# Attention transfers regrouped: values in two halves, other loads in smaller parts at other steps

## The diff under test

Four things change, all in the first stage; PE's, DVE's and POOL's instructions stay as they are, in the same order.

- `values_in(b)` becomes `values_in(b, u)`: 4 transfers of 64 KB for each half of the queries, with a semaphore for each half. The first half of batch b + 1 waits for `times_v(b, 0)` only; the second is issued after `scores(b + 1, 1)`, ahead of `spread_q(b + 2)`.
- On SP `load_x(b + 3)` goes ahead of `values_out(b + 1)` and waits for `keep_k(b + 1)`; `modulation(b + 1)` goes behind the first half of the values, and waits for `scaled_h(b + 2)`.
- The zeroing is done in 13 parts of 3 or 4 tiles: one before the batches, then two in each of batches 1 to 6, at the two `exponent` steps. In batch 0 there is none.
- `load_second` goes in halves (352 KB), of which the second weights' two are issued at the two `exponent` steps of batch 0; `load_first` in quarters (352 KB), one in each of batches 1 to 4, behind `keep_k`.

```diff
-ZEROED = B
+ZEROED = 2 * (B - 2) + 1
+FIRST_PARTS = 4
...
-            def values_in(b):
+            def values_in(b, u):
                 wait(sp, v_w, 16 * (b + 1))
-                wait(sp, z_p, U * b)
+                wait(sp, z_p, U * (b - 1) + u + 1)
                 for o in range(G):
-                    rows = vd[b % 2, :, OC * o:OC * (o + 1)]
-                    sp.dma_start(vbd[KB * o:KB * (o + 1), :, o, :],
-                                 bass.AP(rows.tensor, rows.offset, [[D, KB], [QB * D, N // QB], [1, OC]])).then_inc(v_e, 16)
+                    rows = vd[b % 2, u * BL * QB:, OC * o:OC * (o + 1)]
+                    sp.dma_start(vbd[KB * o:KB * (o + 1), BL * u:BL * (u + 1), o, :],
+                                 bass.AP(rows.tensor, rows.offset, [[D, KB], [QB * D, BL], [1, OC]])).then_inc(v_e[u], 16)
 
             def modulation(b):
                 wait(sp, l2_h, b - 1)
                 wait(sp, mod_ld, 16 * b)
+                if 0 < b < B - 1:
+                    sp.wait_ge(hT_s, b + 2)
...
             for b in range(B):
+                if b > 0:
+                    wait(sp, s_p, U * b + 2)
+                    values_in(b, 1)
                 if b + 1 < B:
                     spread_q(b + 1)
+                if b + 3 < B:
+                    wait(sp, k_s, b + 2)
+                    load_x(b + 3)
                 if b + 1 < B:
                     values_out(b + 1)
-                if b + 3 < B:
-                    load_x(b + 3)
-                if b + 1 < B:
+                    values_in(b + 1, 0)
                     modulation(b + 1)
-                    values_in(b + 1)
...
             def load_first(k):
-                n = STAGE // 2
+                n = STAGE // FIRST_PARTS
...
                 exponent(it, 0)
                 if it == 0:
-                    load_second(1)
-                if it + 1 < ZEROED:
-                    zero(it + 1)
+                    load_second(1, 0)
+                elif after:
+                    zero(2 * it - 1)
                 if after:
                     keep_k(it + 1)
+                if it == 1:
+                    act.wait_ge(mod_p, 3)
+                if 1 <= it <= FIRST_PARTS:
+                    load_first(it - 1)
                 for i in PIECES[it][1:]:
                     piece(i)
                 exponent(it, 1)
-                if it == 1:
-                    act.wait_ge(mod_p, 3)
-                if it in (1, 2):
-                    load_first(it - 1)
+                if it == 0:
+                    load_second(1, 1)
+                elif after:
+                    zero(2 * it)
...
                 wait(pe, pt_s, n + 1)
-                wait(pe, v_e, 16 * G * (it + 1))
+                wait(pe, v_e[u], 16 * G * (it + 1))
```

More of the change, by code:

```diff
@@ L324, in build @@
             "mod_p", "mod_r", "g_sgn", "g_abs", "g_fin", "modT_p", "modT_s", "mod_st", "mod_ld", "ld_gb"))
-        pads, v_z, q_e, v_w, v_e, pb_s = (sem(n) for n in ("pads", "v_z", "q_e", "v_w", "v_e", "pb_s"))
+        pads, v_z, q_e, v_w, pb_s = (sem(n) for n in ("pads", "v_z", "q_e", "v_w", "pb_s"))
+        v_e = [sem(f"v_e{u}") for u in range(U)]
         ln_st, ln_mv, ln_ve, ln_rs, ln_xn = (sem("ln_" + n) for n in ("st", "mv", "ve", "rs", "xn"))
@@ L379, in values_out @@
                 wait(sp, v_s, b + 1)
-                wait(sp, v_e, 16 * G * (b - 1))
+                for u in range(U):
+                    wait(sp, v_e[u], 16 * G * (b - 1))
                 sp.dma_start(vd[b % 2, WIN:WIN + N].rearrange("(u p) d -> p u d", p=P), vS[:, :, :]).then_inc(v_w, 16)
-            def values_in(b):
+            def values_in(b, u):
                 wait(sp, v_w, 16 * (b + 1))
-                wait(sp, z_p, U * b)
+                wait(sp, z_p, U * (b - 1) + u + 1)
                 for o in range(G):
-                    rows = vd[b % 2, :, OC * o:OC * (o + 1)]
-                    sp.dma_start(vbd[KB * o:KB * (o + 1), :, o, :],
-                                 bass.AP(rows.tensor, rows.offset, [[D, KB], [QB * D, N // QB], [1, OC]])).then_inc(v_e, 16)
+                    rows = vd[b % 2, u * BL * QB:, OC * o:OC * (o + 1)]
+                    sp.dma_start(vbd[KB * o:KB * (o + 1), BL * u:BL * (u + 1), o, :],
+                                 bass.AP(rows.tensor, rows.offset, [[D, KB], [QB * D, BL], [1, OC]])).then_inc(v_e[u], 16)
             def modulation(b):
@@ L401, in _ @@
             sp.dma_start(moddram, modrow[:, :]).then_inc(mod_st, 16)
-            values_in(0)
+            for u in range(U):
+                values_in(0, u)
             load_x(2)
@@ L621, in zero, with load_second @@
                 act.dma_start(hslots_t[:, a:z], zeros[:, :].unsqueeze(1).to_broadcast([P, z - a, D])).then_inc(row_z, 16)
-            def load_second(k):
-                act.dma_start(w2_came[k], w2T[:, k].rearrange("p e d -> p (e d)")).then_inc(ld_w2[k], 16)
+            def load_second(k, i):
+                n = E * D // 2
+                act.dma_start(w2_came[k][:, i * n:(i + 1) * n],
+                              w2T[:, k].rearrange("p e d -> p (e d)")[:, i * n:(i + 1) * n]).then_inc(ld_w2[k], 16)
             def load_first(k):
-                n = STAGE // 2
+                n = STAGE // FIRST_PARTS
                 act.dma_start(staged[:, k * n:(k + 1) * n], w13T[:, k * n:(k + 1) * n]).then_inc(ld_ew, 16)
@@ L637, in piece @@
                     k, j = divmod(i - C - 1, E * D // PIECE)
-                    act.wait_ge(ld_w2[k], 16)
+                    act.wait_ge(ld_w2[k], 32)
                     at = slice(j * PIECE, (j + 1) * PIECE)
@@ L679, in _ @@
             act.dma_start(sw2_came, sw2T.rearrange("p f d -> p (f d)")).then_inc(ld_sw, 16)
-            load_second(0)
+            load_second(0, 0)
+            load_second(0, 1)
             zero(0)
@@ L1491, in _ @@
             pe.wait_ge(su_m, SK * AHEAD)
-            pe.wait_ge(ld_ew, 32)
+            pe.wait_ge(ld_ew, 16 * FIRST_PARTS)
             pe.wait_ge(ld_late, 16)
```

## The program it belongs to

```python
mod = (_silu(c) @ wmod).reshape(8, 6, 1, -1)
sa, ca, ga, sb, cb, gb = (mod[:, i] for i in range(6))
ga = (2 * (ga >= 0) - 1) * jnp.maximum(jnp.abs(ga), 0.25)   # gb alike
h = _layernorm(x) * (1 + ca) + sa
q, k, v = (h @ qkv_w.T).reshape(8, 256, 3, 32, 8).transpose(2, 0, 3, 1, 4)
attn = einsum('bhnd,bhmd->bhnm', q, k) * hd ** -0.5
attn = softmax(where(m != 0.0, attn * m, -inf))             # m: the local window
x = x + ga * (einsum('bhnm,bhmd->bhnd', attn, v) as [8,256,256] @ proj_w.T + proj_b)
h = _layernorm(x) * (1 + cb) + sb
scores = sigmoid(h @ gate_w.T)                              # top 2 of 16, weights made to sum to 1
x = x + gb * (shared_mlp(h) + sum over the two experts of weight * mlp_e(h))
```

## Baseline

| what | us |
|---|---|
| three runs | 431.46, 431.33, 429.45 (median 431.33) |
| the profiled execution, its own time | 430.57 |
| its span, first to last instruction | 428.8 |
| PE busy in the span | 369.1 (86%) |
| DVE busy | 295.1 (69%) |
| ACT, POOL busy | 157.6, 124.2 |

### Its profile

The page is one execution under the profiler, slowest core; times in us unless marked ns, Lnnn a source line. Parts: engine busy times, 40 slices in busy tenths (PEclk is TensorE's granted clock), DMA queues, the critical chain, the costliest instruction groups (busy, mean ns, idle before and its releaser), DMA issues.

```text
span 428.8 us, 12815 instructions
## 1 busy us (share of the span) xinstructions
PE 369.1 (86%) x5218; PEld 276.6 (65%) x5218; DVE 295.1 (69%) x595; ACT 157.6 (37%) x374; POOL 124.2 (29%) x140
## 2 busy tenths in 40 slices
PE   7866988989989999778797956799999999999972
PEld 4546777767868787767543445577777777764452
DVE  2756495957878798889847687466666666631566
ACT  1142243343634554221115100255555555521510
POOL 6300004012120413030367585034443444440000
PEclk9998898989999999896886979699999999999968
DMA  8766434646363635336022623233334332104823
GB/s 287 233 155 175 124 107 127 134 122 138 101 137 96 146 101 114 101 84 130 3 73 92 214 76 101 58 99 123 113 106 122 113 104 74 39 3 126 267 73 123
DMA packets 55046, 50.52 MB, mean 118 GB/s; under 512 B 22122, under 2 KB 50195, under 8 KB 54684
## 3 DMA queue, kind: packets, MB, share of 16 engines
q1 hardware_dynamic: 42704, 28.68, 25.6%
q10 hardware_dynamic: 8492, 12.62, 9.3%
q0 software_dynamic: 3792, 8.40, 5.4%
HBM read 28.75 MB, written 20.79 MB: 116 GB/s over the span
## 4 chain that ended last, share of the span: by engine, by line
PE 68%; DVE 16%; issue 8%; DMA 3%; POOL 2%; ACT 2%; ACTq 0%; SPq 0%; DVEq 0%; POOLq 0%
PE bank L1472 11%; PE bank L1487 10%; PE bank L1250 6%; PE bank L1315 6%; PE bank L1361 5%; PE bank L1269 4%; PE bank L1297 4%; PE bank L1424 4%; PE bank L1288 4%; PE bank L1330 3%; PE bank L1480 2%; PE bank L1455 2%; DMA first_region<-wmod 2%; PE bank L1308 2%; PE bank L1280 2%
## 5 line engine op out<-in xcount | busy, mean ns | idle before, releaser
L530 POOL DMA_INDIRECT yrows<-second_region,sloti x47 | 46.3, 985 | 78.2 <-ACT second_region L729 76.7
L1487 PE MATMUL bank<-w,second_region 88*128 x188 | 48.5, 380 | 0.6 <-DVE second_region L1118 0.6
L1472 PE MATMUL bank<-first_region,second_region 128*128 x141 | 43.7, 319 | 3.6 <-DVE second_region L1108 2.1
L1361 PE MATMUL bank<-xT_region,sw 128*128 128x512 f32 (+1 forms) x96 | 46.1, 636 | 0.0
L1472 PE MATMUL bank<-region,second_region 128*128 x141 | 43.5, 318 | 0.0
L477 POOL TENSOR_TENSOR rstd2s<-ve,cft 128x2 f32<-128x2 f32 x8 | 5.6, 705 | 130.7 <-DVE ve L881 130.7
L1315 PE MATMUL bank<-region 128*32 128x16 f32 x2048 | 34.9, 212 | 6.5 <-issue 6.5
L499 POOL DMA_INDIRECT hslots<-hx,posi x32 | 35.9, 1121 | 13.8 <-issue 9.0
L1315 PEld LDWEIGHTS bank<-region 128*32 128x32 f32 x2048 | 35.0, 159 | 6.7 <-issue 6.7
L1424 PE MATMUL bank<-sw,second_region 128*128 128x256 f32 (+1 forms) x96 | 26.7, 439 | 10.2 <-DVE second_region L1067 5.8
L1487 PEld LDWEIGHTS bank<-w,second_region 88*128 88x128 f32 x188 | 32.0, 190 | 4.0 <-issue 1.3
(11 more groups left out here) (173 smaller groups left out, 702.9 us busy)
## 6 DMA issues: line engine op xcount, KB each, us to landing
second_region<-hslots SPq DMA_DIRECT2D x47, 128.0 KB, 2.1
hslots<-zeros ACTq DMA_DIRECT2D x7, 768.0 KB
region<-vd SPq DMA_DIRECT2D x32, 128.0 KB, 4.4
region<-yrows SPq DMA_DIRECT2D x16, 256.0 KB, 5.8
modb<-moddram SPq DMA_DIRECT2D x8, 384.0 KB, 4.3
xs<-x SPq DMA_DIRECT2D x8, 256.0 KB, 4.0
vd<-second_region SPq DMA_DIRECT2D x8, 256.0 KB, 2.2
out<-xs SPq DMA_DIRECT2D x8, 256.0 KB, 2.1
```

The source lines that it names most:

```text
L530: gp.indirect_dma_start(yrows, bass.IndirectOffsetOnAxis(ap=sloti[:, s:s + 1], axis=0), yo[:, s % RING, :], None, bounds_check=TOPK * T - ...
L1361: last = pe.matmul(o[0:p], sw13[:, c, half * SI + f * P:half * SI + f * P + p], xT[:, c, g * GT * P:(g + 1) * GT * P], start=c == 0, stop= ...
L1472: last = pe.matmul(UP(s), parts[:, s % 2, m, c * P:(c + 1) * P], w13[c][:, bass.ds(experts[s], 1), :], start=m == c == 0, stop=m == EXACT ...
L1487: last = pe.matmul(YP(s), hT2[0:IH, s % 2, k, :], w2[:, k, bass.ds(experts[s], 1), :], start=k == 0, stop=k == 1)
```

## On the chip

Faster: a run takes 3.8% less time than it did.

The changed kernel takes 415.67 us, median of 4 runs (414.95 to 415.96), against 431.39 us for the kernel before beside it (429.45 to 434.90, 4 runs): a ratio of 0.9624, 95% interval 0.9561 to 0.9688, faster. The forecast was 416.5 with a range of 410 to 427.5. The profiled execution took 415.77 us with a span of 414.0; of before it was 430.57 and 428.8, so 14.8 us went where 14.1 were forecast. The sum is right. Several of its terms are not, as the rest shows.

A forecast was written before the change was run, and what follows sets the result against it. It took PE's own sequence plus eight holes, 14.40 us, waiting for instruction blocks, to bound the kernel. Gains of 7.91 us of holes and 6.23 of clock, 14.1 off 430.57, gave 416.4, stated as 416.5, range 410 to 427.5.

The forecast's parts named there:

- What a hole is: PE has used up an instruction block and the next stood behind a large transfer; eight holes, 14.40 us in all.
- Zeroing in smaller parts: Batches 1, 2 and 6, first exponent: 4 tiles instead of 6 leave less hole; gain 2.28 us of 6.52.
- each hole can be asked for by itself: what stands before its block now?: All of PE: instructions stay in place, so blocks end at the same instructions and each hole is judged separately.
- Second weights in halves: Batch 0, hole at 37.31: 352 KB ahead of the block instead of 704 + 768 KB; gain 2.66 us.
- the hole of 3.66 would vanish but for the floor: Batch 0: the block's own passing (about 0.3 us) and q, x and modulation still there leave 1.0 us.
- Values and modulation: Holes at 107.17 and 127.73: three bursts with gaps instead of one, both holes taken as gone; gain 2.46 us.
- late by itself: Rival for the whole kernel: blocks are late whatever traffic precedes them, so nothing moves, 430.6 us; chance 0.08.
- x moved: Holes at 99.82 and 121.14: x goes ahead of v's write, 0.75 us left of 1.76; gain 1.01 us.
- New bursts: 18 transfers at steps that had none may hold other blocks; charged 0.5 us, bounds 0 and 9.5.
- Clock: Behind the long holes: all four falls of PE's clock to half go; gain 6.23 us.
- The queues: SP and ACT issuing more transfers at new steps: charged at nought, 5 us if ACT had no room.

The follow-up runs named there:

- e4_alone: Changed kernel with 44 zeroing tiles at batch 6's second exponent, second weights in batch 3, first weights behind the attention: 411.48 us, 0.9529 of the kernel before.
- e1_sp: Kernel before with SP's part of the change only (values in halves, x and modulation moved): 422.55 us, 0.9767 of the kernel before.
- e5_halves: Kernel before with only the values in halves, x and modulation at their old steps: 423.55 us, 0.9855 of the kernel before.
- e2_act: Kernel before with ACT's part of the change only (13 zeroings, weights in halves and quarters): 420.67 us, 0.9748 of the kernel before.
- e7_again: The changed kernel once more, unchanged, for a second profile: 416.44 us in one run.
- e9_after: The changed kernel, unchanged, profiled a third time: 418.27 us, 0.971 of the kernel before.
- e3_size: Changed kernel with other zeroing sizes at the first exponents: none in batch 1, 9 tiles in batch 2, 10 in batch 6: 419.86 us in one run.
- e8_dealt: Changed kernel with zeroing dealt to other steps, second weights' halves in batches 1 and 2, first weights behind the attention: 412.96 us, 0.9567 of the kernel before.

## Review

### Why the prediction was right, and where it was not

**What a hole is** held. PE waits for a block: in the eleven traces 69 holes of 0.3 us or more, from 33 to 190 us, end on no semaphore, and behind each PE goes on 1.24 to 1.66 us after a packet of q8 has ended. The block waits for what is queued, and in batch 6 the hole's length goes in the main by size: 0.30 us with no tile (`e4_alone`), 1.31 with 4, 2.29 with 6, 3.73 with 10. But 6 tiles also made 1.46 and 1.74 (`e1_sp`, `e5_halves`), so a part of batch 6's gain is not the smaller zeroing's.

**Zeroing in smaller parts.** Batches 1 and 6 were forecast at 1.45 and 1.53 us and measured 1.32 and 1.31. Batch 2 was forecast at 1.26 by the same step and had none, for another reason: the values in halves let its block through before the zeroing. The step "each hole can be asked for by itself: what stands before its block now?" failed there, since it left out when the block is asked for.

**Second weights in halves.** Forecast 1.0 us left, bounds 0.2 to 2.0; 0.62 in the first execution, 2.92 and 3.14 in the next two, with a fall. The step "the hole of 3.66 would vanish but for the floor" was mis-sized: 352 KB together with x, the modulation and q still hold the block by about 3 us, and it takes the weights' leaving the batch to bring it to 0.9 to 1.2. That the first profile agreed was luck.

**Values and modulation.** Of the two holes taken as gone 127.73 is; 107.17 stays at 0.51 (0.23 in the two later executions). The values had not caused it: with the values whole it is 0.23 in `e2_act`. After, the DMA queues from 91.5 to 94.5 us, and then from 94.5 to 95.9:

```profile
DMA packets 0, 0.00 MB, mean 0 GB/s; under 512 B 0, under 2 KB 0, under 8 KB 0
...
q8 instruction: 1, 0.02, 5.5%
```

For 3 us nothing at all is on the queues, and then the block comes, too late by half a microsecond. Its packet starts 4.4 us after PE went on from the hole ahead of it: at 104.96 after 100.53 before the change, at 94.59 after 90.17 with it, with and without the values in between, and so in ten of the eleven traces (4.7 in `e7_again`). The hole goes by the packet's own time: 0.50 or 0.51 us in the four traces where it took 1.24 to 1.39 us, 0.23 or none where it took 0.92 to 1.19. This one is the rival "late by itself", which I had given 0.08 for the whole kernel; it is true of one hole of eight. The Trainium skill, "Runtime: NRT & Kernel Launch", section "Instruction fetch mechanics", calls the cost of such a border mostly hidden. By count that agrees, with eight holes to the 42 packets of the earlier trace rows; by cost it does not: a border costs 0.5 us here on idle queues, and up to 4.92 us (`e5_halves`, batch 0) behind transfers.

**x moved.** Forecast 0.75 us left of 1.76; measured 0.46 + 0.36 = 0.82. `e5_halves` against `e1_sp`, 1.55 + 1.05 us without and 1.01 + 0.30 with, shows that the moves of x and the modulation together did it for the second hole. For the first, 0.71 us before, they do not: it is 1.01 in `e1_sp`, and 0.46, 0.26 and 0.52 in the three executions of after.

**New bursts.** Charged with 0.5 us; 0.12, 2.15 and 0.93 in the three executions. The one that counts is at 130.32, where the second zeroing of batch 4 was put: 0.41, 1.24 with a fall, and 1.21 without. Batches 4 and 5, which I had called nearly free of holes, were not quite: the 1.95 us at 127.73 stand in batch 4.

**Clock.** "The longest hole left is 1.53 us, shorter than the 1.95 that kept the clock. So all four falls go" failed. A single hole that kept the clock is no threshold: the clock fell behind two holes of 1.3 us in the first execution, behind those of 2.92 and 1.24 in the second, behind that of 3.14 in the third. 6.23 us were credited. In the first execution the fall of batch 0 and of batch 2 went; that of batch 1 stayed with 0.82 + 0.85 us (1.84 and 2.58 against 1.02 and 1.73) and that of batch 6 with 0.54 + 1.16. It also had a fall that before has not: behind a wait of 3.35 us for q, ahead of the first scores, the clock was at half from 26.4 to 29.8 us, and `times_v(0, 0)` began 1.0 us later than before.

**Why the sum was right all the same.** In the first execution batch 2 gave 1.7 us and batch 0 1.5 more than forecast, batches 1 and 6 together 2.8 less, for their falls. In the other two batch 0 gave 2.5 and 3.4 less and the new bursts 1.7 and 0.4 less, batch 2 again 1.7 more, and steps that I had at nought 1.7 and 1.4 more. So the direction and the bounds are shown. That the middle of the range was met within 1 us is no evidence for each term.

**The queues** charged at nothing cost nothing that shows: the steps to (1,0), (2,0) and (6,0) are 13.67 to 13.72 us in the first execution of after, as in an undisturbed batch.

### What to carry to other kernels

A large transfer that belongs to nobody nearby still has a neighbour: the instruction blocks of the engine that works through small instructions fastest. Look in the chain for pieces in which the engine waits for nothing, find the instruction queue's packet just before each ends, and ask both what stood ahead of it and whether the block before it was late already; then move the burst to a step in which no block is due, rather than only cut it. And profile the same kernel more than once before a term of a microsecond is believed: here the terms moved by up to 4.9 us between executions while the total moved by 1.2.

### What the runs showed of the hardware that I had not expected

- Lateness is handed on. The block of batch 2 passed at 87.3 us before and at 77.4 after, behind the step's zeroing or ahead of it, by when the block before it had landed (82.7 and 75.1 us). The zeroing's size does not explain it: with the same 6 tiles as before the block started ahead of them in `e5_halves` and just as they began in `e1_sp`.
- The clock does not fall by a hole's length alone: 1.32 us in batch 1 with a fall (after) and without (`e9_after`); between 1.1 and 2.0 us 6 of 24 fell; a wait of 2.83 us ahead of the first scores kept it (before). What else decides it stays open.
- A block can be late on idle queues: 0.51 us at 96.82, with no packet for 3 us before it. Such a block is asked for at one place of PE's stream: this one's packet starts when 3630 to 3633 of the 10436 matmuls and weight loads have started, in ten of eleven traces.
- The largest burst did not make the longest hole: 44 tiles of zeroing at one step made a hole of 2.95 us and one of 0.53 behind them (`e4_alone`), 10 tiles at another step 3.73 (`e3_size`). In steps the two cost about the same: those to `times_v(7, 0)` and `(7, 1)` took 27.5 us in `e4_alone` against 23.7 to 24.2 in the three executions of after, that to `(6, 1)` 11.6 in `e3_size` against 7.8 to 9.5. `e4_alone` has the lowest median of all, though from 2 runs and on another chip than `e8_dealt`, so the two are not ranked.
